# A fused LoRA and fp8 FFN kernel: dummy products at the start, another order of the first loads, and one packed load of constants

## The edit

The order of the first loads becomes f0 w1 x1 w2 x2 w3 x3 a c w4 w5 w6 w7 b. A's product for chunk 0 stands ahead of k tile 4. TensorE multiplies a bf16 tile of ones 14 times (512 columns each, into a part of PSUM that is overwritten later) before its first wait. The scalings and the indices become columns of the array of constants, which is one load on SyncE's queue, behind A, in place of four on ScalarE's. VectorE forms its low parts in the order of `START`.

```diff
-START = [... for what in "f0 w1 x1 w2 w3 x2 w4 w5 x3 w6 a w7 b".split()]
+START = [... for what in "f0 w1 x1 w2 x2 w3 x3 a c w4 w5 w6 w7 b".split()]
+WARM_UP = 14
+FIRST_AX_AT = 4
...
-    s_row = small("s_row", ADAPTERS)
-    s_col = small("s_col", 1)
-    idx_i = small("idx_i", BATCH, i32)
+    s_col = consts_sb[:, P + BATCH + ADAPTERS + 2:P + BATCH + ADAPTERS + 3]
+    s_row = consts_sb[:, CONSTS - BATCH - ADAPTERS:CONSTS - BATCH]
+    idx_i = consts_sb[:, CONSTS - BATCH:CONSTS].bitcast(i32)
...
@@ sync
+                elif what == "c":
+                    sp.dma_start(consts_sb[:, :], consts).then_inc(small_landed, 16)
@@ tensor
+            pe.wait_ge(ones_ready, 1)
+            for _ in range(WARM_UP):
+                nc.tensor.matmul(sum_ps.rearrange("p (a n) -> p a n", n=P), ones_bf[:, :],
+                                 ones_bf[:, :].unsqueeze(1).broadcast_to([P, HALF // P, P]), start=True, stop=True)
             pe.wait_ge(x_first_ready, 1)
...
             for k in range(1, KT):
-                if k == KT - 1:
+                if k == FIRST_AX_AT:
                     pe.wait_ge(x_hi_ready, PAIRS)
                     pe.wait_ge(a_hi_ready, 1)
                     pe.wait_ge(a_lo_ready, 1)
                     a_times_x(0)
@@ scalar
-            nc.scalar.dma_start(consts_sb[:, :], consts).then_inc(small_landed, 16)
-            nc.scalar.dma_start(s_row[:, :], scal_row).then_inc(small_landed, 16)
-            nc.scalar.dma_start(s_col[:, :], scal_col).then_inc(small_landed, 16)
-            nc.scalar.dma_start(idx_i[:, :], idx).then_inc(idx_landed, 16)
@@ vector
-            for p in range(PAIRS):
-                first_split_x(p)
-                split_w(2 * p)
-                if p < PAIRS - 1:
-                    split_w(2 * p + 1)
-            split_a(0)
-            dve.wait_ge(small_landed, 16 * 3)
-            dve.wait_ge(idx_landed, 16)
+            first_split_x(0)
+            split_w(0)
+            for what, n in START[1:]:
+                if what == "x":
+                    first_split_x(n)
+                elif what == "w" and n < KT - 1:
+                    split_w(n)
+                elif what == "a":
+                    split_a(n)
+            dve.wait_ge(small_landed, 16)
```

More of the change, by code:

```diff
@@ L70 @@
 BETWEEN |= {(6, j): (f"x_lo {2 * j}", f"x_lo {2 * j + 1}") for j in range(PER_CHUNK)}
-START = [(what[0], int(what[1:] or 0)) for what in "f0 w1 x1 w2 w3 x2 w4 w5 x3 w6 a w7 b".split()]
+START = [(what[0], int(what[1:] or 0)) for what in "f0 w1 x1 w2 x2 w3 x3 a c w4 w5 w6 w7 b".split()]
 TERM_GROUPS = 4
+WARM_UP = 14
+FIRST_AX_AT = 4
 FP8E4_MAX = 240.0
@@ L81, with adaln_ffn @@
 CAST_FIRST = 3
-def adaln_ffn(nc, x_t, x_rows, idx, W, wb_rows, A, B, scal_row, scal_col, consts, block, weight, bias, out):
+def adaln_ffn(nc, x_t, x_rows, W, wb_rows, A, B, block, weight, bias, consts, out):
     f32, f32r, bf16 = mybir.dt.float32, mybir.dt.float32r, mybir.dt.bfloat16
@@ L155, in small @@
         return at(name, place, [parts, cols], dt)
-    CONSTS = P + BATCH + ADAPTERS + 2
+    CONSTS = P + 2 * BATCH + 2 * ADAPTERS + 3
     consts_sb = small("consts_sb", CONSTS)
@@ L161, in adaln_ffn @@
     adapter_row = consts_sb[:, P + BATCH:P + BATCH + ADAPTERS]
-    adapter_col = consts_sb[:, CONSTS - 2:CONSTS - 1]
-    part_col = consts_sb[:, CONSTS - 1:CONSTS]
+    adapter_col = consts_sb[:, P + BATCH + ADAPTERS:P + BATCH + ADAPTERS + 1]
+    part_col = consts_sb[:, P + BATCH + ADAPTERS + 1:P + BATCH + ADAPTERS + 2]
+    s_col = consts_sb[:, P + BATCH + ADAPTERS + 2:P + BATCH + ADAPTERS + 3]
+    s_row = consts_sb[:, CONSTS - BATCH - ADAPTERS:CONSTS - BATCH]
+    idx_i = consts_sb[:, CONSTS - BATCH:CONSTS].bitcast(i32)
     ones = small("ones", P)
@@ L224, in adaln_ffn @@
         sem("first_x_lo_ready"), sem("first_xa_ready"), sem("first_xa_lo_made"))
-    a_landed, b_landed, small_landed, idx_landed = (
-        sem("a_landed"), sem("b_landed"), sem("small_landed"), sem("idx_landed"))
+    a_landed, b_landed, small_landed = sem("a_landed"), sem("b_landed"), sem("small_landed")
     x_hi_ready, w_hi_ready, w_lo_ready, x_lo_ready = (
@@ L767, in _ @@
                     act.wait_ge(b_hi_ready, 1)
-                    act.wait_ge(small_landed, 16 * 3)
+                    act.wait_ge(small_landed, 16)
                     nc.scalar.activation(b_abs[:, :], b_hi[:, :].bitcast(f32), ACT.Abs,
-                                         scale=s_col[:, 0:1]).then_inc(b_abs_ready, 1)
+                                         scale=s_col).then_inc(b_abs_ready, 1)
             for j in range(1, PER_CHUNK):
@@ L964, in _ @@
             dve.wait_ge(w_first_ready, 1)
-            for p in range(PAIRS):
-                first_split_x(p)
-                split_w(2 * p)
-                if p < PAIRS - 1:
-                    split_w(2 * p + 1)
-            split_a(0)
-            dve.wait_ge(small_landed, 16 * 3)
-            dve.wait_ge(idx_landed, 16)
-            then(nc.vector.tensor_copy(idx_f[:, :], idx_i[:, :]),
+            first_split_x(0)
[8 more added lines that the diff above has]
+            dve.wait_ge(small_landed, 16)
+            then(nc.vector.tensor_copy(idx_f[:, :], idx_i),
                  nc.vector.tensor_copy(ident_bf[:, :], ident))
-            then(nc.vector.tensor_scalar(sel[:, :], idx_f[:, :], adapter_col, s_col[:, 0:1], ALU.is_equal, ALU.mult))
+            then(nc.vector.tensor_scalar(sel[:, :], idx_f[:, :], adapter_col, s_col, ALU.is_equal, ALU.mult))
             for c in range(CHUNKS):
@@ L1001, in _ @@
             then(nc.vector.tensor_reduce(cand_idx[:, :], cand_idx_parts[:, :], AX.X, ALU.add))
-            then(nc.vector.scalar_tensor_tensor(cand_s[:, :], adapter_row, cand_idx[:, 0:1], s_row[:, :],
+            then(nc.vector.scalar_tensor_tensor(cand_s[:, :], adapter_row, cand_idx[:, 0:1], s_row,
                                                 ALU.is_equal, ALU.mult))
@@ L1178 @@
     adapters = np.repeat(np.arange(ADAPTERS, dtype=np.float32), RANK)
-    consts = np.concatenate([np.eye(P, dtype=np.float32), on_all(np.arange(BATCH, dtype=np.float32)),
-                             on_all(np.arange(ADAPTERS, dtype=np.float32)), adapters[:, None],
-                             np.arange(P, dtype=np.float32)[:, None]], axis=1)
+    consts = [np.eye(P, dtype=np.float32), on_all(np.arange(BATCH, dtype=np.float32)),
+              on_all(np.arange(ADAPTERS, dtype=np.float32)), adapters[:, None],
+              np.arange(P, dtype=np.float32)[:, None], np.repeat(f(L0_cond_scalings), RANK)[:, None],
+              on_all(f(L0_cond_scalings))]
     shared = {
@@ L1186 @@
         "B": laid_out(f(L0_cond_Bm), 0, 2, 1).reshape(ROWS, D),
-        "scal_row": on_all(f(L0_cond_scalings)),
-        "scal_col": np.repeat(f(L0_cond_scalings), RANK)[:, None],
-        "consts": consts,
         "block": np.kron(np.eye(ADAPTERS), np.ones((RANK, RANK))).astype(np.float32),
@@ L1200 @@
         arrays = {"x_t": laid_out(seqs[order].reshape(CHUNKS, N, PAIRS, 2, P), 0, 2, 4, 3, 1),
-                  "x_rows": seqs[order].reshape(TOKENS, D), "idx": on_all(f(itok_B_0_6)[order]), **shared}
+                  "x_rows": seqs[order].reshape(TOKENS, D), **shared,
+                  "consts": np.concatenate(consts + [on_all(f(itok_B_0_6)[order].view(np.float32))], axis=1)}
         in_maps.append({f"in_{name}": np.ascontiguousarray(a) for name, a in arrays.items()})
```

## The program it belongs to

```python
# x (32, 128, 1024) f32; W (1024, 1024); A (8, 16, 1024); Bm (8, 1024, 16)
H = jnp.einsum('btd,od->bto', x, W)
xa = jnp.einsum('btd,brd->btr', x, A[idx])
h = H + jnp.einsum('btr,bor->bto', xa, Bm[idx]) * s[idx][:, None, None]
amax_x, amax_w = jnp.max(jnp.abs(h)), jnp.max(jnp.abs(weight))
x_scale = amax_x / 358.4
w_scale = jnp.maximum(amax_x, amax_w) / 358.4
out = jnp.einsum('bsd,od->bso', fp8(h / x_scale) * x_scale, fp8(weight / w_scale) * w_scale) + bias
return x + out
```

## Baseline

| | |
|---|---|
| time, median of 3 runs | 239.23 us (237.97, 239.23, 265.1) |
| profiled execution: time | 239.06 us |
| its span on the slowest core, 6 | 237.0 us |
| spans of all cores | 233.4 to 237.0 us |
| TensorE busy | 218.5 us, 92% |
| VectorE, ScalarE, GpSimd busy | 143.3, 107.3, 24.9 us |

### Profiler output for the unedited kernel

One profiled execution on the slowest core, in us unless ns is written; L12 is line 12 of the kernel. 1 busy time (PEld: TensorE's weight loads), 2 busy tenths in 40 slices (PEclk: granted clock), 3 DMA queues, 4 the chain that ended last, 5 costly groups with the idle time before them and its releaser, 6 DMA issues.

```text
span 237.0 us, 2586 instructions; the slowest of 8 cores (233.4 to 237.0 us)
## 1 busy us (share of the span) xinstructions
PE 218.5 (92%) x999; PEld 171.4 (72%) x999; DVE 143.3 (60%) x209; ACT 107.3 (45%) x102; POOL 24.9 (11%) x19
## 2 busy tenths in 40 slices
PE   0389999999989999999999999999999999997894
PEld 0368887788868888888878877888788787673343
DVE  0156605918674944856886998782236237579963
ACT  2465673358737347891580449030331110068610
POOL 0000000001224404431400000000002001003200
PEclk9999999999999999999999999999999999999999
DMA  4999970351699990825405220000000201139996
GB/s 74 321 299 330 350 251 0 126 173 57 190 261 315 299 357 8 261 84 177 158 22 177 55 122 3 0 0 0 3 0 0 88 0 50 62 97 260 210 264 237
DMA packets 10961, 34.03 MB, mean 144 GB/s; under 512 B 1600, under 2 KB 2112, under 8 KB 10944
## 3 DMA queue, kind: packets, MB, share of 16 engines
q1 hardware_dynamic: 9504, 30.48, 39.7%
q0 software_dynamic: 864, 3.21, 6.0%
q10 hardware_dynamic: 576, 0.11, 0.6%
HBM read 31.70 MB, written 2.10 MB: 143 GB/s over the span
## 4 chain that ended last, share of the span: by engine, by line
PE 76%; DVE 14%; DMA 4%; issue 2%; ACT 1%; SPq 1%; DVEq 0%
PE h_ps L437 43%; PE h_ps L531 6%; PE h_ps L455 6%; PE side L422 4%; DMA w_land<-in_W 4%; PE h_ps L663 4%; DVE sq_sum L901 2%; DVE tok_max L895 2%; DVE weight_q L1137 2%; PE h_ps L466 2%; PE h_ps L594 2%; PE h_ps L467 2%; DVE h_own L1124 1%; DVE h_own L1020 1%; DVE q L1126 1%
## 5 line engine op out<-in xcount | busy, mean ns | idle before, releaser
L437 PE MATMUL h_ps<-w_hi,x_hi 128*128 128x512 f32 x496 | 122.0, 397 | 10.5 <-ACT w_hi L724 9.5
L437 PEld LDWEIGHTS h_ps<-w_hi,x_hi 128*128 128x128 f32 x496 | 94.8, 192 | 31.4 <-issue 10.8
L895 DVE TENSOR_REDUCE tok_max<-h_ps 128x1 f32<-128x1024 f32 x27 | 33.0, 1224 | 30.0 <-PE h_ps L455 29.9
L701 ACT ACTIVATE sq<-x_land_odd 128x2048 bf16<-128x2048 f32 x8 | 15.2, 1904 | 16.9 <-DVE sq_sum L901 16.9
L701 ACT ACTIVATE sq<-x_land_even 128x2048 bf16<-128x2048 f32 x8 | 15.3, 1906 | 16.4 <-DVE sq_sum L901 16.4
L694 ACT ACTIVATE x_hi<-x_land_even 128x1024 fp32r<-128x1024 f32 x15 | 15.4, 1055 | 15.5 <-DMA x_land_even<-in_x_t 12.7
L368 POOL TENSOR_TENSOR w_sq_sum<-w_sq_sum,w_sq 128x1152 bf16<-128x1152 bf16 x7 | 17.6, 2520 | 41.7 <-ACT w_sq L707 41.7
L455 PE MATMUL h_ps<-b_hi,xa_hi 128*128 128x512 f32 x62 | 19.0, 395 | 0.9 <-DVE xa_hi L867 0.9
L694 ACT ACTIVATE x_hi<-x_land_odd 128x1024 fp32r<-128x1024 f32 x16 | 16.3, 1052 | 5.5 <-DMA x_land_odd<-in_x_t 5.0
L422 PE MATMUL side<-x_hi,a_hi 128*128 128x512 f32 x56 | 16.5, 400 | 0.0
L455 PEld LDWEIGHTS h_ps<-b_hi,xa_hi 128*128 128x128 f32 x62 | 11.4, 188 | 4.4 <-DVE xa_hi L867 2.2
(11 more groups left out here) (165 smaller groups left out, 234.0 us busy)
## 6 DMA issues: line engine op xcount, KB each, us to landing
x_land_odd<-in_x_t SPq DMA_DIRECT2D x16, 512.0 KB, 5.2
x_land_even<-in_x_t SPq DMA_DIRECT2D x15, 512.0 KB, 5.4
weight_f<-in_weight SPq DMA_DIRECT2D x8, 512.0 KB, 12.0
w_land<-in_W SPq DMA_DIRECT2D x7, 512.0 KB, 14.2
res<-in_bias SPq DMA_DIRECT2D x4, 512.0 KB, 8.2
res<-in_x_rows POOLq DMA_DIRECT2D x4, 512.0 KB, 8.5
out<-res SPq DMA_DIRECT2D x7, 256.0 KB, 4.8
x_land_even<-in_x_t SPq DMA_DIRECT2D x2, 256.0 KB, 7.0
```

The source lines that it names most:

```text
L437: nc.tensor.matmul(ps[:, hs], x_hi[:, c % 2, k, tok(j)], w_hi[:, k, hs], start=k == 0, stop=False)
L701: nc.scalar.activation(sq[:, :, :], x_land[c % 2][:, ks, :], ACT.Square).then_inc(squared, 1)
L895: nc.vector.tensor_reduce(tok_max[:, n:n + 1], h, AX.X, ALU.max, apply_absolute_value=True).then_inc(screened, 1)
```

## On the chip

The kernel now needs 0.91% more time.

| | before | after |
|---|---|---|
| time, median | 239.04 us (4 runs) | 240.89 us (4 runs, 240.4 to 242.67) |
| ratio | | 1.0091, 95% interval 1.0046 to 1.0136 |
| profiled execution: time, span of the slowest core | 239.06, 237.0 us (core 6) | 240.47, 238.7 us (core 3) |
| spans of the other cores | 233.4 to 236.5 us | 234.8 to 236.2 us |

The kernel became 0.9% slower. In 18 later runs of the kernel before, against which the first four experiments stand, the median was 238.41 us. In some executions one die runs at a lower clock throughout, whatever the kernel; this befell two of the four runs of the third experiment and every run of the last two (there cores 4 to 7 are read), so these three have no ratio.

The account below looks back on a forecast made before the run. In chunk 0 TensorE was held up by data and its clock. Warm-up and order 0.1 us, small loads 1.2 and tile 7's low part 0.3 summed to 1.6 us off 239.2; predicted 237.4 us, range 235.8 to 238.9.

Parts of the forecast that it names:

- The loads move forward by 1.2 us: First tiles of chunk 0: one transfer behind A replaces ScalarE's small loads, moving the tiles forward by about 1.2 us.
- What the fast clock gives is mostly swallowed by waits for data: TensorE in chunk 0: the faster early products mostly turn into waits, so warm-up and order bring about 0.1 us.
- The last wait is A's low part: Chunk 0: A's product can start at 24.1 us, after A's cast and low part, if the queue runs as now.
- The sum for B's first product: End of chunk 0: from 24.1 us, A's product 3.6, four k tiles 10.0, tile 7's correction 0.9, giving 38.6 us.
- the 0.3 us: Chunk 0: gain from tile 7's low part, which in the kernel before comes late behind A's product.
- warm-up and order alone bring about 0.1 us: End of chunk 0: without the move of the small loads, 38.6 us instead of 38.74 us.
- Today this point is reached at 38.74 us: End of chunk 0 in the kernel before, 38.74 us, the point against which the forecast 38.6 us was set.
- the gap ahead of A's product drops the clock: Strongest way to slower: A's product and part of tile 4 at 1.2 GHz; slower by over 2% had chance 0.03.
- The price, 3.2 us: Added time if A's product and part of tile 4 run at 1.2 GHz: 3.2 us.
- The 242.3 us: Kernel time in the strongest way to slower: loads don't move, and the dropped clock costs 3.2 us more.
- the base of 239.2 us: Time of the kernel before, from which the forecast took off 1.6 us.

Follow-up runs that it names:

- the first four experiments: Changed kernel without warm-up 240.61 us; with old order of loads and of A's product 236.78; kernel before plus warm-up 238.34 and 238.38; changed kernel, A's product late 241.60.
- the third experiment: The kernel before with the 14 warm-up products added and nothing else: 238.34 and 238.38 us in the two runs that can be compared.
- the last two: Changed kernel with ten products filling the gaps, 244.23 us; changed kernel with both old orders and no warm-up, 243.05 us; kernel before on that chip 243.88 us.

## Looking back

### Why the prediction was wrong

It said 237.4 us (235.8 to 238.9). Measured were 240.89 us, against 239.04 before, ratio 1.0091.

**The main cause.** The new order of loads puts x's last tiles and A ahead of W's tiles 4 to 7. TensorE then runs out of work behind k tiles 2 and 3: its idle time from its first product of W to B's first product, in chunk 0, rises from 1.1 to 4.2 us on the mean core. A's product becomes the last thing that waits for data, with 14.6 us of work behind it. In that stretch the granted clock falls to half on some cores: on the slowest core it was 0.5 from 24 to 31 us, and A's product to B's first took 17.8 us, not 14.6, which costs 3.2 us. With the old order put back (A's product late again, warm-up and packed constants kept) the kernel took 236.78 us, ratio 0.9928. With A's product late but the new order of loads it took 241.60 us, ratio 1.0120. The two differ by the order of the loads alone, which is shown as the cause; what makes the clock fall within it isn't.

How much is the clock's can be read from the spans of the cores in the four runs of the changed kernel. The 12 of 32 whose mean granted clock stayed at 0.995 or more lie at 234.7 to 236.3 us, and the slowest core of each run, whose clock was 0.979 to 0.993, at 238.5 to 240.9. The slowest core of the kernel before lay at 236.4 us in the median of 16 of its later runs. Without falls the change would have been worth about nothing (an estimate from these spans).

**The loads move forward by 1.2 us: right.** W's tile 1 is cast at 9.9 us instead of 11.1, mean of the cores, and with the packed constants alone, without warm-up and with the old order, at 9.9 too. Four loads with 576 packets on ScalarE's queue had 3.5% of the DMA time of the first 40 us, 1.4 us. The Trainium skill says in "DMA: Bandwidth & Descriptors", section "Bandwidth", that transfers under 64 KB are bound by their descriptors. Three of the four were such (4, 0.5 and 16 KB, the fourth 85), and the trace agrees: 0.11 MB in 1.4 us is 80 GB/s, where the large loads moved 9.50 MB in 73.5% of the time, 320 GB/s (both estimates from the queues' shares).

**What the fast clock gives is mostly swallowed by waits for data: right.** Without the warm-up products the kernel took 240.61 us, ratio 1.0080, the same within the intervals. A's product started at 22.4 us without them and 22.3 with them: up to there TensorE's busy time fell from 11.9 to 10.3 us, and its idle time rose from 2.6 to 4.2.

**The last wait is A's low part (what A's rounding leaves over), with A's product, four k tiles and a correction behind it: right.** 14.6 us lie between A's product and B's. The sum for B's first product was 38.6 us with the loads as they were, less 1.2 us for their shift and 0.3 us for the low part of W's tile 7, 37.1 us; the seven cores without a fall in that stretch stand at 35.7 to 37.4. But the 0.3 us was taken off twice. In the kernel before the correction of tile 7 does start 0.55 us behind the product ahead of it, where 0.23 is the step:

```profile
37.02 0.39 PE L467 MATMUL h_ps<-w_lo,x_hi 128*128 128x512 f32 x1
37.57 0.47 PE L466 MATMUL h_ps<-w_hi,first_x_lo 128*128 128x512 f32 x1 [0.16 <-DVE w_lo L918]
```

The 38.6 us is made of products without that gap, so the forecast sum should have been 37.4 us.

**The step that failed first: "warm-up and order alone bring about 0.1 us", which rests on "Today this point is reached at 38.74 us".** With the packed constants and the warm-up kept, the new order and the early A's product cost 4.1 us (240.89 us, against 236.78 with the old order), and B's first product came at 37.3 us on the mean core instead of 35.4; without the one core that fell it is 36.9. The 38.74 us is true of core 6, the slowest in the profiled execution, whose products came at the slow step (0.43 us apart, not 0.23) until 18 us and whose data came late. The mean core of before stands at 36.8 us, the earliest at 34.9. The time is set by the slowest of eight, so an earlier end on core 6 does count, but only as far as the next core and only in executions with such a straggler: its span was 237.0 us, where 236.4 is usual for the slowest. Against the mean core the change was worth nothing even before the clock, 36.9 against 36.8.

**The step that failed second, and cost more: "the gap ahead of A's product drops the clock" was set aside as the unlikely way to slower, with a chance of 0.03 to the kernel being slower by over 2% and no part of the range.** The price, 3.2 us, was that of the slowest core in the profiled execution; other cores paid from 1.6 us (in the kernel without warm-up) up. The 242.3 us built on it also assumed that the loads stay where they were; less 1.5 us for those it is 240.8, near the 240.89 measured in part by luck, as the base of 239.2 us had core 6 in it. What was wrong is the chance of a fall, and so the range: a fall on any of eight cores sets the time. In the four runs of the changed kernel 20 of 32 cores had a mean granted clock of 0.994 or less, two to seven in each run; in those 16 of the kernel before it was 1 of 128. It doesn't need the warm-up products: without these the clock fell as well. With ten products in the two gaps none of the eight cores fell between 18 and 32 us, and B's first product stood at 37.2 us on the four that kept the full clock, on another chip. That points to the gaps. The Trainium skill, "TensorE: Matmul & The Clock Gate", section "HAM oscillation", has TensorE throttled again when it waits for DMA between k tiles, with waits of about 3 to 5 us. The trace agrees in that gaps came ahead of the fall, but they were shorter: 1.48 and 1.53 us on the slowest core, the second of them a wait for A's low part.

**What stays open:** why, with like gaps, one core falls and another doesn't; and how the 0.7% of the old order splits between warm-up and packed constants. Two runs with the warm-up alone (238.34 and 238.38 us, against 238.41) and the cores at like clocks with the packed constants alone (mean span 235.5 us, against 236.4) point to the constants.

### What to carry to other kernels

Before a load is moved ahead, count the work that TensorE can do while it waits for what has been moved back: here the order of loads alone, x's last tiles and A ahead of four tiles of W or behind most of them, was worth 4.8 us, the falls of the clock included. Read every core, not the slowest, for where a stage ends: what is gained on a straggler counts only as far as the next core, and what befalls any one core counts in full. When TensorE runs at its fast level, gaps of 1.5 us in front of a long run of products were followed by a fall on some cores here, so count that chance in the range. To put the gaps early, where later waits can hide a fall (with the old order of loads it fell between 8 and 18 us and the kernel was still faster), or to fill them is worth trying; neither was shown by itself to gain time.

### What the runs showed of the hardware

The granted clock can fall while TensorE is fully busy, after the gaps are over: on the slowest core of the changed kernel A's product began at 22.4 us with the clock at 1.00 and the clock fell at 24 us, in the midst of it, for 7 us. Ahead of that fall stood gaps of 1.48 and 1.53 us, about 4 us apart; core 1 of the same execution kept its clock at 1.00 through one of 2.31 us in front of A's product.

At the start the granted clock of the profile doesn't show the slow level. On core 6 of the kernel before, where products came 0.43 us apart, the stretches say

```profile
14.00:15.00 1.00, 1.00 (x4) 0.76 (x3) 0.61 (x1) 0.99 (x1) 0.00 (x0) 1.00 1.05 291
15.00:16.00 1.00, 1.00 (x4) 0.81 (x3) 0.43 (x1) 0.82 (x1) 0.00 (x0) 1.00 1.08 295
```

that is, a granted clock of 1.00. In these traces only falls behind the first products at the fast step appear as 0.50. In the first microseconds the step between products tells the level (0.43 us or 0.23 us), not that column.
